# Pair dots of the last tile in two parts: 23 features one group earlier, the last four straight from PSUM

## What was changed

In the last tile the dots of features 0 to 22 (`BLOCKS`, three blocks now) are computed with group 34 of 36, one group before the last, and go through DRAM as before; blocks 0 and 2 are stored and loaded by SyncE's queue, block 1 by ScalarE's. The dots of the last four features with all 27 come after the last group (`interact_late`), into a bank that the transposes used, and ScalarE and VectorE copy them from PSUM to `z` (`copy_late`), feature by feature into a quadrant of 32 partitions; the five partitions left in each quadrant hold the ones row and the dense context. In the other three tiles those four features have the same place in `z`, and come there from DRAM with four loads (`load_late`). Eight features are held back instead of eleven, the first-layer sum of the pairs signals once per tile, and the dynamic DMA scratch is 4096 instead of 8192. The order of the gathers is as before.

```diff
@@ -15,28 +15,35 @@
 W_AHEAD = 5
 SPLIT_SLOTS = 6
 SM_SLOTS = 2
-SCRATCH = 8192
+SCRATCH = 4096
 N = T * G
 SEQ = tuple(x for i in range(5) for x in ((0, 2 * i), (0, 2 * i + 1), (1, i)) if x[1] < G)
 SEQ += tuple((1, g) for g in range(5, G)) + tuple((t, g) for t in (2, 3) for g in range(G))
-FIRST = tuple(SEQ.index((t, 0)) for t in range(T))
 LAST = tuple(SEQ.index((t, G - 1)) for t in range(T))
-HELD = 11
-FIRST_HALF = 3
-BETWEEN = 2
-BLOCKS = ((0, 11), (11, 18), (18, 23), (23, 27))
-NZ = len(BLOCKS)
-AUX = 1 + NDENSE
-ROW0 = (0, 0, 0, AUX)
+HELD = 8
+FILL = 1
+BLOCKS = ((0, 11), (11, 18), (18, 23))
+NB = len(BLOCKS)
+LATE = 23
+NL = F - LATE
+NZ = NB + 1
+QUAD = 32
+HALF = QUAD // 2
+AUX0 = F
+AUX_ROWS = tuple(QUAD * q + r for q in range(NL) for r in range(AUX0, QUAD))
+DENSE_RUNS = ((0, AUX0 + 1, 4), (4, QUAD + AUX0, 5), (9, 2 * QUAD + AUX0, 5), (14, 3 * QUAD + AUX0, 2))
 NW = F + NZ
 NA = NW + 2
-QUAD = 32
-HALF = QUAD // 2
 ETI = P * F + QUAD - F
-assert all(e * (e - a) + r <= P for (a, e), r in zip(BLOCKS, ROW0))
+assert all(e * (e - a) <= P for a, e in BLOCKS)
 def features_summed(n):
...
@@ -132,6 +145,30 @@
             return LAST.index(n - k) if n - k in LAST[:T - 1] else None
+        def store_dots(queue, r):
+            a, e = BLOCKS[r] if r < NB else (LATE, F)
+            queue.dma_start(scratch[r], dots[:, a:e, :].rearrange("p g i -> p (g i)")).then_inc(dots_stored[r], 16)
+        def load_block(queue, r):
+            a, e = BLOCKS[r]
+            pairs, w = e * (e - a), (e - a) * QUAD
+            src = bass.AP(tensor=scratch[r].tensor, offset=0, ap=[[QUAD, pairs], [QUAD * w, 4], [1, QUAD]])
+            queue.dma_start(z[0:pairs, r, :].rearrange("p (j i) -> p j i", j=4), src).then_inc(z_loaded[r // 2], 16)
+        def load_late(queue):
+            for q in range(NL):
+                w = NL * QUAD
+                src = bass.AP(tensor=scratch[NB].tensor, offset=q * QUAD, ap=[[w, F], [QUAD * w, 4], [1, QUAD]])
+                queue.dma_start(z[QUAD * q:QUAD * q + F, NB, :].rearrange("p (j i) -> p j i", j=4), src).then_inc(late_loaded, 16)
+        def copy_late(copy, js):
+            for j in js:
+                for q in range(NL):
+                    src = late_ps[QUAD * j:QUAD * j + F, 0:NL * QUAD].rearrange("p (i q) -> p q i", q=NL)[:, q, :]
+                    copy(z[QUAD * q:QUAD * q + F, NB, QUAD * j:QUAD * (j + 1)], src).then_inc(late_copied, 1)
         @block.sync
         def _(sp):
             sp.dma_start(idx[:], ids.rearrange("(t p) f -> p t f", p=P)).then_inc(ids_loaded, 16)
@@ -152,24 +189,26 @@
                 load_w(n)
             sp.dma_start(b2_sb[:], b2.partition_broadcast(P)).then_inc(const_loaded, 16)
             sp.dma_start(w3_sb[:], w3.partition_broadcast(P)).then_inc(const_loaded, 16)
-            sp.wait_ge(z_zeroed, 2)
+            sp.wait_ge(z_filled, 1)
             for t in range(T):
                 if t > 0:
-                    sp.wait_ge(z_ready, 2 * t)
-                sp.dma_start(z[1:AUX, NZ - 1, :], dense_t[:, t * P:(t + 1) * P]).then_inc(dense_loaded, 16)
+                    sp.wait_ge(z_ready, 3 * t)
+                for d, row, k in DENSE_RUNS:
+                    sp.dma_start(z[row:row + k, NZ - 1, :], dense_t[d:d + k, t * P:(t + 1) * P]).then_inc(dense_loaded, 16)
                 sp.wait_ge(dots_copied, 2 * (t + 1))
                 if t > 0:
-                    for h in range(2):
-                        sp.wait_ge(z_loaded[h], 32 * t)
-                for r, (a, e) in enumerate(BLOCKS):
-                    sp.dma_start(scratch[r], dots[:, a:e, :].rearrange("p g i -> p (g i)")).then_inc(dots_stored[r], 16)
-                for r, (a, e) in enumerate(BLOCKS):
+                    sp.wait_ge(z_loaded[0], 32 * t)
+                    sp.wait_ge(z_loaded[1], 16 * t)
+                    sp.wait_ge(late_loaded, 16 * NL * t)
+                mine = range(NZ) if t < T - 1 else (0, 2)
+                for r in mine:
+                    store_dots(nc.sync, r)
+                for r in mine:
                     sp.wait_ge(dots_stored[r], 16 * (t + 1))
-                    pairs, w = e * (e - a), (e - a) * QUAD
-                    src = bass.AP(tensor=scratch[r].tensor, offset=0, ap=[[QUAD, pairs], [QUAD * w, 4], [1, QUAD]])
-                    sp.dma_start(z[ROW0[r]:ROW0[r] + pairs, r, :].rearrange("p (j i) -> p j i", j=4),
-                                 src).then_inc(z_loaded[r // 2], 16)
+                    if r < NB:
+                        load_block(nc.sync, r)
+                    else:
+                        load_late(nc.sync)
             sp.wait_ge(y_t_ready, 1)
             sp.dma_start(out, y_t[:]).then_inc(out_stored, 16)
             sp.wait_ge(out_stored, 16)
...
@@ -207,7 +246,7 @@
                 nc.scalar.activation(w_hi[:, n, :], w_raw[:, n % W_SLOTS, :], ACT.Copy).then_inc(w_hi_ready, 1)
             def finish_h1(t):
-                act.wait_ge(h1_done, 2 * (t + 1))
+                act.wait_ge(h1_done, t + 1)
                 if t > 0:
                     act.wait_ge(h1t_done, 2 * t)
                 for h in range(2):
@@ -232,6 +271,18 @@
                     finish_h1(after(n, 5))
                 if after(n, 6) is not None:
                     split_h1t_hi(after(n, 6))
+            act.wait_ge(dots_copied, 2 * T)
+            act.wait_ge(z_loaded[0], 32 * (T - 1))
+            store_dots(nc.scalar, 1)
+            act.wait_ge(z_ready, 3 * (T - 1))
+            act.wait_ge(dots_stored[1], 16 * T)
+            load_block(nc.scalar, 1)
+            act.wait_ge(late_done, 1)
+            copy_late(lambda out, in_: nc.scalar.activation(out, in_, ACT.Copy), (0, 1))
+            act.wait_ge(late_copied, 4 * NL)
+            act.wait_ge(dense_loaded, 16 * len(DENSE_RUNS) * T)
+            act.wait_ge(h1_done, T - 1)
+            nc.scalar.activation(z_hi[:, NB, :], z[:, NB, :], ACT.Copy).then_inc(late_hi_ready, 1)
             finish_h1(T - 1)
             split_h1t_hi(T - 1)
             act.wait_ge(y_t_done, 1)
...
@@ -241,7 +292,7 @@
         def _(dve):
             nc.vector.memset(z[:], 0.0).then_inc(z_zeroed, 1)
             dve.wait_ge(z_zeroed, 1)
-            nc.vector.memset(z[0:1, NZ - 1, :], 1.0).then_inc(z_zeroed, 1)
+            nc.vector.memset(z[:, NB, :], 1.0).then_inc(z_filled, 1)
             nc.vector.memset(emb_sm[:, :, P * F:ETI], 0.0).then_inc(pads_ready, 1)
             def split(n):
...
@@ -265,21 +316,27 @@
                 if t > 0:
                     for r in range(NZ):
                         dve.wait_ge(dots_stored[r], 16 * t)
+                e = F if t < T - 1 else LATE
                 for h in range(2):
                     dve.wait_ge(dots_done, 2 * t + h + 1)
                     nc.vector.tensor_copy(
-                        dots[:, :, h * HALF:(h + 1) * HALF],
-                        dot_ps[h][:, 0:HALF * F].rearrange("p (i g) -> p g i", g=F)).then_inc(dots_copied, 1)
-            def split_z(t, h):
-                dve.wait_ge(z_loaded[h], 32 * (t + 1))
-                if h == 1:
-                    dve.wait_ge(dense_loaded, 16 * (t + 1))
-                if t > 0:
-                    dve.wait_ge(h1_done, 2 * t)
-                v = slice(2 * h, 2 * h + 2)
-                nc.vector.tensor_copy(z_hi[:, v, :], z[:, v, :]).then_inc(z_hi_ready, 1)
-                dve.wait_ge(z_hi_ready, 2 * t + h + 1)
+                        dots[:, 0:e, h * HALF:(h + 1) * HALF],
+                        dot_ps[h][:, 0:HALF * F].rearrange("p (i g) -> p g i", g=F)[:, 0:e, :]).then_inc(dots_copied, 1)
+            def split_z(t, part):
+                if part < 2:
+                    dve.wait_ge(z_loaded[part], (32, 16)[part] * (t + 1))
+                elif t < T - 1:
+                    dve.wait_ge(late_loaded, 16 * NL * (t + 1))
+                    dve.wait_ge(dense_loaded, 16 * len(DENSE_RUNS) * (t + 1))
+                if t > 0:
+                    dve.wait_ge(h1_done, t)
+                v = (slice(0, 2), slice(2, 3), slice(3, 4))[part]
+                if part < 2 or t < T - 1:
+                    nc.vector.tensor_copy(z_hi[:, v, :], z[:, v, :]).then_inc(z_hi_ready, 1)
+                    dve.wait_ge(z_hi_ready, 3 * t + part + 1)
+                else:
+                    dve.wait_ge(late_hi_ready, 1)
                 nc.vector.tensor_tensor(z_lo[:, v, :], z[:, v, :], z_hi[:, v, :].bitcast(fp32),
                                         ALU.subtract).then_inc(z_ready, 1)
...
@@ -314,15 +371,18 @@
                 if after(n, 2) is not None:
                     copy_dots(after(n, 2))
                 if after(n, 4) is not None:
-                    split_z(after(n, 4), 0)
-                    split_z(after(n, 4), 1)
+                    for part in range(3):
+                        split_z(after(n, 4), part)
                 if after(n, 6) is not None:
                     split_h1t_lo(after(n, 6))
                 if after(n, 8) is not None:
                     finish(after(n, 8))
```

(63 more changed lines are left out.)

## The program it belongs to

```python
e = jnp.stack([tbl_0[ids[:, 0]], ..., tbl_26[ids[:, 26]]], axis=1)      # (512, 27, 128), f32
inter = jnp.einsum('bfd,bgd->bfg', e, e)
flat_inter = inter[:, TRIU_I, TRIU_J]                                   # 351 pairs, np.triu_indices(27, k=1)
z = jnp.concatenate([e.reshape(512, -1), flat_inter], axis=1)
h = jnp.concatenate([z, dense_ctx], axis=1)                             # 3456 + 351 + 16 = 3823 columns
h = jnp.maximum(h @ W_top1 + b_top1, 0.0)                               # W_top1 3823 x 512
h = jnp.maximum(h @ W_top2 + b_top2, 0.0)                               # W_top2 512 x 256
y = h @ W_top3                                                          # W_top3 256 x 1
```

## The kernel as it stood

| what | value |
|---|---|
| time, median of 3 runs | 169.6 us (168.48 to 170.53) |
| the profiled execution | 168.71 us, span 166.9 us |
| TensorE (PE) busy | 129.4 us, 78% of the span |
| GpSimd (POOL) busy | 105.2 us, 63% |
| VectorE (DVE) busy | 77.6 us, 46% |
| ScalarE (ACT) busy | 44.2 us, 26% |

### One profiled run, no edit

The page is one execution under the profiler, slowest core; times in us unless marked ns, Lnnn a source line. Parts: engine busy times, 40 slices in busy tenths (PEclk is TensorE's granted clock), DMA queues, the critical chain, the costliest instruction groups (busy, mean ns, idle before and its releaser), DMA issues.

```text
span 166.9 us, 3711 instructions
## 1 busy us (share of the span) xinstructions
PE 129.4 (78%) x1570; PEld 100.6 (60%) x1570; DVE 77.6 (46%) x152; ACT 44.2 (26%) x87; POOL 105.2 (63%) x114
## 2 busy tenths in 40 slices
PE   0025976584999679959999989999994997988782
PEld 0014754462676467747778768887782886865551
DVE  1365798498654223442532734554344255520312
ACT  3554566455431111112310205121110132100030
POOL 4777777787777777777777777777777774000000
PEclk9999999999699999999999999999999999999698
DMA  5887679779721222472222732221237221005100
GB/s 115 308 273 220 211 249 284 269 214 266 238 63 47 52 58 51 124 151 52 62 58 83 165 78 51 59 51 47 63 101 165 56 60 47 4 6 138 26 0 0
DMA packets 19425, 19.05 MB, mean 114 GB/s; under 512 B 10829, under 2 KB 13713, under 8 KB 19409
## 3 DMA queue, kind: packets, MB, share of 16 engines
q1 hardware_dynamic: 15952, 11.74, 23.4%
q0 software_dynamic: 3456, 7.08, 16.7%
HBM read 17.04 MB, written 1.77 MB: 113 GB/s over the span
## 4 chain that ended last, share of the span: by engine, by line
PE 39%; POOL 27%; DMA 14%; issue 11%; DVE 5%; SPq 2%; ACT 1%; DVEq 0%; ACTq 0%
POOL rows L189 27%; PE h_ps L341 24%; PE dot_ps L369 8%; DMA z<-scratch_dram 6%; DMA scratch_dram<-dots 4%; PE tr_ps L336 3%; DMA rows<-tbl_dram,idx 3%; PE h_ps L400 2%; SPq L165 2%; DVE dots L270 1%; DMA idx<-ids_dram 1%; DVE z_lo L283 1%; DVE z_hi L281 1%; PE dot_ps L390 1%; DVE emb_hi L255 0%
## 5 line engine op out<-in xcount | busy, mean ns | idle before, releaser
L189 POOL DMA_INDIRECT rows<-tbl_dram,idx x108 | 104.5, 968 | 34.2 <-issue 31.4
L341 PE MATMUL h_ps<-w_hi,emb_hi 128*128 128x512 f32 x108 | 46.8, 433 | 0.0
L255 DVE CAST emb_hi<-tr_ps 128x384 fp32r<-128x384 f32 x36 | 20.1, 558 | 51.7 <-ACT emb_sm L202 51.5
L202 ACT ACTIVATE emb_sm<-tr_ps 128x384 f32<-128x384 f32 x36 | 20.1, 558 | 90.1 <-PE tr_ps L336 90.1
L341 PE MATMUL h_ps<-w_hi,emb_lo 128*128 128x512 f32 x108 | 43.9, 406 | 0.0
L341 PE MATMUL h_ps<-w_lo,emb_hi 128*128 128x512 f32 x108 | 43.4, 402 | 0.0
L336 PE MATMUL tr_ps<-ident,rows 128*128 128x128 f32 x108 | 19.4, 290 | 25.6 <-DMA rows<-tbl_dram,idx 25.6
L336 PEld LDWEIGHTS tr_ps<-ident,rows 128*128 128x128 f32 x108 | 12.9, 145 | 32.7 <-DMA rows<-tbl_dram,idx 20.8
L261 DVE TENSOR_TENSOR w_lo<-w_raw,w_hi 128x512 fp32r<-128x512 f32 x33 | 21.4, 688 | 6.3 <-ACT w_hi L207 6.3
L341 PEld LDWEIGHTS h_ps<-w_hi,emb_lo 128*128 128x128 f32 x108 | 21.0, 194 | 4.9
L341 PEld LDWEIGHTS h_ps<-w_lo,emb_hi 128*128 128x128 f32 x108 | 21.2, 196 | 3.3
(11 more groups left out here) (30 smaller groups left out, 53.3 us busy)
## 6 DMA issues: line engine op xcount, KB each, us to landing
w_raw<-w_emb_dram SPq DMA_DIRECT2D x27, 256.0 KB, 3.7
rows<-tbl_dram,idx POOLq DMA_INDIRECT x108, 2.7
w_raw<-w_rest_dram SPq DMA_DIRECT2D x4, 256.0 KB, 3.8
scratch_dram<-dots SPq DMA_DIRECT2D x4, 176.0 KB, 2.0
w_raw<-w_dram SPq DMA_DIRECT2D x2, 256.0 KB, 3.4
scratch_dram<-dots SPq DMA_DIRECT2D x4, 112.0 KB, 2.3
scratch_dram<-dots SPq DMA_DIRECT2D x4, 80.0 KB, 2.3
scratch_dram<-dots SPq DMA_DIRECT2D x4, 64.0 KB, 2.5
```

Source lines behind the costliest of these rows:

```text
L189: nc.gpsimd.indirect_dma_start(out=rows[:, n % ROW_SLOTS, c, :], out_offset=None, in_=tables[f][:, :], in_offset=bass.IndirectOffsetOnAxis ...
L202: nc.scalar.activation(dst, tr_ps[n % TR_BANKS][:, 0:GF * P].rearrange("p (f b) -> p b f", f=GF), ACT.Copy).then_inc(emb_sm_ready, 1)
L255: nc.vector.tensor_copy(hi, src).then_inc(hi_ready, 1)
L341: return nc.tensor.matmul(h1_ps[t % 2][:], lo if m == 2 else hi, (w_lo if m == 1 else w_hi)[:, w, :], start=start and m == 0, stop=stop an ...
```

## Forecast, written ahead of the run

Gathers were taken to set the time until late, then TensorE the end. Savings of 4.7 us, less 1.3 for late dots, plus 0.2, gave 3.6 us: from 169.6 to about 166.0, put at 165.8 us (164.0 to 168.0).

## On the chip

New time over old: 1.0301, so slower.

The changed kernel took 173.64 us (median of 4 runs, 172.65 to 175.16), the kernel before beside it 169.04 us. The ratio is 1.0301, 95% interval 1.0187 to 1.0416: slower by about 3%, where 165.8 us was forecast. The profiled execution took 172.65 us, span 170.8 us.

A forecast was written before the change was run, and what follows sets the result against it.

The forecast's parts named there:

- the idle stretch before the last transposes: TensorE idles 1.25 us before the last group's transposes; three more features before that point were to fill it.
- the wait for z: TensorE's 1.89 us idle for z_lo near the end; expected to go, with store and load starting some 4 us earlier.
- 128 late dots: Small dots of the last four features, added on the path in the last tile; taken at 1.29 us.
- the rate of a half: Pace of one half of the old last-tile dots, 1.29 us, assumed for the late dots because they load as much weight.
- 1.58 us of low clock: Last tile's twelve products took 4.62 us against 3.04 the tile before; this slow-clock excess was expected to go.
- narrower early dots: Dots of 23 features, run one group earlier in the last tile; expected to save about 0.2 us.
- the strongest way to slower: Halved descriptor scratch: GpSimd waits about 0.1 us at each of 108 gathers, some 11 us, time 180 us; slower had 0.07.

## Afterwards

### Why the prediction was wrong

The forecast was 3.6 us of gain; the kernel became some 4.6 us slower. The main cause: TensorE waited 2.16, 1.53 and 2.48 us, 6.17 us in all, for its own instructions, in rows of dots (the small matmuls that make the pair products) that the change made longer.

- That the idle stretch before the last transposes (1.25 us) and the wait for z (1.89 us) would go was right. Neither is in the trace after the change: the copies and splits of the late dots ended by 158 us, and the products that need them began at 161.42.
- That 128 late dots would take 1.29 us, as a half of the dots before, was the first wrong term. The 128 records of a half are not 128 dots: a half is 64 dots, and each dot is two matmuls with two weight loads; the late dots are 256 matmuls and took 0.83 + 1.25 + 0.81 = 2.89 us without their waits, 1.6 us more.
- That dots run on at the rate of a half, however many stand in a row, was the step that failed most; the sum held no wait for instructions, and the late dots with their two waits took 6.90 us where it had 1.29. In the kernel before, with two features between the halves, the wait had been only 0.64 us; the change put both halves back to back and the 256 late matmuls almost behind them. The trace shows 254 to 256 instructions from wait to wait, and a block of instructions of about 16 KB usable 4.0 and 3.7 us after the one before, while 128 dots matmuls with their loads are done in 1.25 us. The kernel before, with nothing changed but its two features moved out from between the halves, got a wait of 2.27 us instead of 0.64. The changed kernel with the same instructions spread among the features had 0.47 us of such waits instead of 6.17 in its longest execution, and took 170.76 us (the kernel before 168.86 beside it); its last stage gave part of the gain back, 2.61 us of idle TensorE for copies and splits of z in VectorE's list and 4.62 us for the last twelve products. With the splits moved ahead of the copies as well, no such wait of 0.05 us is left, and it took 167.78 us (168.12 beside it). With the scratch put back the waits stayed at 6.3 us, and without the last tile's stores and loads at 6.0 us, so neither is the cause.
- The Trainium skill, in "Runtime: NRT & Kernel Launch", section "Instruction fetch mechanics", says that instructions are refilled in 16 KiB blocks of 256 while the current block is executed, and that crossing a boundary is mostly hidden. This trace agrees with the block (14 transfers, 0.23 MB); in its rows of dots the crossing is not hidden, 1.5 to 2.5 us each.
- That 1.58 us of low clock would be saved was wrong as well: the products of the pairs ran at full clock, but the granted clock fell during the third wait and was 0.50 for 3.6 us of the features ahead of them, and that cost 2.0 us. With one late dot instead of 128 the same 33 products still took 9.00 us instead of 9.68, so the late waits alone do not account for it.
- The sum by the rows: -1.25 - 1.89 - 1.58 for what went, +2.0 of clock, +2.89 of late dots, +5.53 of waits (6.17 less the 0.64 of before), -0.25 for narrower early dots (2.54 us against 1.29 + 0.89 + 0.61), +5.5 us. The two spans differ by 3.9, 1.6 us less. Of this, 0.7 us was gained ahead of the stretch: the transposes of the last group but one begin only 0.7 us later (140.79 against 140.05 us), although two features more, of 0.7 us each, stand ahead of them. Another 0.4 us lies behind the products, from the next step on ScalarE to the end: 6.4 us after (from 164.41), 6.8 before (from 160.15). The remaining 0.5 us was not traced to a cause.
- That the halved scratch was the strongest way to slower was wrong (it would have made GpSimd wait at each gather): a gather takes 969 ns after the change and took 968 before, and with the scratch put back the waits of TensorE were the same (one run, of 175.5 us).

What was right in the idea shows once the instructions are spread and the splits of z stand ahead of the late copies: the ratio to the kernel before is 0.9919 (0.9878 to 0.996). The medians of all runs, 167.78 and 168.12 us, are only 0.2% apart, so a gain over the kernel before is small and not sure.

### What to carry to other kernels

Before moving small matmuls together, count instructions, two matmuls and two weight loads for each f32 product of this size, and set them against the rate at which blocks of 256 come: here a row of dots uses a block in a third of the time that the next one takes. An "issue" wait (one for which the profile names nothing that ends it) of 0.6 us inside such a row in the profile before is the sign that the supply is at its limit, and that the longer work between the rows is what hides it. When work behind a stage is moved ahead of it, look at what then waits in program order behind the last step, as the splits of z did here.

### What the runs showed of the hardware

- TensorE's instructions came about 16 KB at a time, and in rows of small matmuls the next block was usable 3.7 to 4.3 us after the one before: 4.0 and 3.7 us in the changed kernel, 4.3 and 3.7 with the scratch put back, 3.8 and 3.7 without the last tile's stores and loads. Two transfers of the changed kernel, seen closely, began 1.4 and 1.1 us after TensorE had stepped into the block before. What sets that time was not tried.
- An f32 product with 128 weight columns and 16 columns out cost 149 ns for each of its two matmuls, over a stretch at a mean granted clock of 0.74 in which weight loads were busy throughout; with 32 weight columns, four side by side, 9.8 ns (1.25 us for 128) at full clock.
- Single executions of one kernel differ by 2 us and more before the last stage. In the changed kernel the 12 products of the tile before took 3.14 us at full clock; in the run with one late dot and in the one without stores they took 4.42 and 4.61 us at a lower one (means 0.66 and 0.63). Stretches that start at a common event (here 23.5, 23.8 and 23.2 us) compare better than spans do.
